# A graph layer's opening reordered: moments first, normalising moved to ScalarE, edge work behind it, gathers released tile by tile

## What was changed

- VectorE computes all the moments first, and the scale and shift of a chunk as soon as its root is there; it normalises only the last chunk itself. ScalarE normalises the first four chunks.
- The stores of the last two chunks are swapped in order.
- VectorE's work on the edge rows comes after its last chunk. TensorE transposes the sources first of all, and the other three lists after the third chunk.
- `aggT` is set by VectorE in place of ScalarE; the last two chunks of it after the first four one-hot matrices.
- GpSimd no longer waits for all 25 transposes before it gathers; gather c waits for the transpose of tile c, whose memory it overwrites. The wait for all five stores stays.
- TensorE starts the first pass without waiting for the edge columns and the flag, which it waits for after k and q of tile 0.
- The weights of the later stages, which were all issued at tile 2 of the first pass, are issued one per tile, those of the graph's MLP first.

```diff
--- before.py
+++ after.py
@@ -169,7 +169,7 @@
 
     S = {n: sem(n) for n in (
         "first_loaded", "rest_loaded", "edges_loaded", "pads", "w_cleared", "consts", "masks", "dve", "src_cast", "edge_rows", "edge_cols", "src_ready", "cols_ready", "flag_ready",
-        "ln_var", "ln_std", "sp_past", "xs_ready", "xs_T", "xT_done", "xn_stored", "eps_ready", "agg_set",
+        "ln_var", "ln_std", "ln_shift", "xs_last", "mlp_loaded", "sp_past", "xs_ready", "xs_T", "xT_done", "xn_stored", "eps_ready", "agg_set",
         "kv_steps", "kv_sums", "pe_kq", "kq_min", "kq_exp", "kq_ready", "kx_acc", "den_sum", "den_ready",
         "onehots", "win_ready", "win_added", "x_summed", "pool_past", "dve_past", "act_past", "pe_past",
         "mT_ready", "m_ready", "mv_ready", "sd_ready", "z1_ready", "zT_ready",
@@ -211,8 +211,8 @@
                  (row_b2[:, :], spread(a["L0_mix_b2"])), (row_gb2[:, :], spread(a["L0_gnn_b2"])))
         for t, v in first:
             sp.dma_start(t, v, allow_slow_non_contiguous=True).then_inc(S["first_loaded"], 16)
-        for c in range(CHUNKS):
-            sp.wait_ge(S["xs_ready"], (c + 1) * NB)
+        for c in (*range(CHUNKS - 2), CHUNKS - 1, CHUNKS - 2):
+            sp.wait_ge(S["xs_last" if c == CHUNKS - 1 else "xs_ready"], NB if c == CHUNKS - 1 else (c + 1) * NB)
             sp.dma_start(xn_rows[c * NB * P:(c + 1) * NB * P, :].rearrange("(j p) d -> p j d", p=P), xs[:, c * NB:(c + 1) * NB, :]).then_inc(S["xn_stored"], 16)
 
     def pool_prologue(pool):
@@ -262,26 +262,37 @@
             act.wait_ge(S["ln_var"], c + 1)
             act.activation(std[:, c * NB:(c + 1) * NB], mv[:, c * NB:(c + 1) * NB, 1], ACT.Sqrt, bias=epsln[:, 0:1]).then_inc(S["ln_std"], 1)
 
+        def normalise(c):
+            act.wait_ge(S["ln_shift"], c + 1)
+            for t in tiles_of(c):
+                act.activation(xs[:, t, :], xres[:, t, :], ACT.Identity, scale=rstd[:, t:t + 1], bias=shift2[:, t:t + 1]).then_inc(S["xs_ready"], 1)
+
         def turn(c):
             for t in tiles_of(c):
                 act.wait_ge(S["xs_T"], t + 1)
                 act.activation(xT[:, :, t * P:(t + 1) * P], halves(T_BANKS[t % 3][:, 0:D]), ACT.Copy).then_inc(S["xT_done"], 1)
-            if c == 0:
-                act.wait_ge(S["eps_ready"], 1)
-            act.wait_ge(S["xT_done"], (c + 1) * NB)
-            act.activation(aggT[:, :, c * NB * P:(c + 1) * NB * P], xT[:, :, c * NB * P:(c + 1) * NB * P], ACT.Copy, scale=eps1[:, 0:1]).then_inc(S["agg_set"], 1)
+
+        def keep_columns(n, t):
+            act.wait_ge(S["edge_cols"], n + 2)
+            act.activation(t[:, :].rearrange("p (g j) -> p j g", j=CH), bank[3 + n][:, 0:NCH].rearrange("p (j g) -> p j g", j=CH), ACT.Copy).then_inc(S["cols_ready"], 1)
 
         root(0)
         act.wait_ge(S["edges_loaded"], 144)
         act.activation(r_src[0:GROUPS, :], r_int[0:GROUPS, 1, :], ACT.Copy).then_inc(S["src_cast"], 1)
-        for c in range(1, CHUNKS):
-            root(c)
-            turn(c - 1)
-            if c == 2:
-                for n, t in enumerate((c_loc, c_w, c_dst)):
-                    act.wait_ge(S["edge_cols"], n + 2)
-                    act.activation(t[:, :].rearrange("p (g j) -> p j g", j=CH), bank[3 + n][:, 0:NCH].rearrange("p (j g) -> p j g", j=CH), ACT.Copy).then_inc(S["cols_ready"], 1)
-        turn(CHUNKS - 1)
+        for c in range(CHUNKS - 1):
+            root(c + 1)
+            normalise(c)
+        for c in range(CHUNKS):
+            turn(c)
+            if c == CHUNKS - 3:
+                keep_columns(0, c_loc)
+                keep_columns(1, c_w)
+        keep_columns(2, c_dst)
+
+    def set_sums(dve, c):
+        nodes = slice(c * NB * P, (c + 1) * NB * P)
+        dve.wait_ge(S["xT_done"], (c + 1) * NB)
+        dve.tensor_scalar(aggT[:, :, nodes], xT[:, :, nodes], eps1[:, 0:1], None, ALU.mult).then_inc(S["agg_set"], 1)
 
     def dve_prologue(dve):
         def moments_of(c):
@@ -293,28 +304,34 @@
                 ins = dve.bn_aggr(mv[:, t, :], stats[:, t, :])
             ins.then_inc(S["ln_var"], 1)
 
-        def normalise(c):
+        def shift_of(c):
+            tiles_ = slice(c * NB, (c + 1) * NB)
             dve.wait_ge(S["ln_std"], c + 1)
-            dve_link(dve, dve.reciprocal(rstd[:, c * NB:(c + 1) * NB], std[:, c * NB:(c + 1) * NB]))
-            for t in tiles_of(c):
-                dve.tensor_scalar(xs[:, t, :], xres[:, t, :], mv[:, t, 0:1], rstd[:, t:t + 1], ALU.subtract, ALU.mult).then_inc(S["xs_ready"], 1)
+            dve_link(dve, dve.reciprocal(rstd[:, tiles_], std[:, tiles_]))
+            dve.scalar_tensor_tensor(out=shift2[:, tiles_], in0=mv[:, tiles_, 0], scalar=-1.0, in1=rstd[:, tiles_], op0=ALU.mult, op1=ALU.mult).then_inc(S["ln_shift"], 1)
 
         dve.memset(r_w[FULL:FULL + 2, :], 0.0).then_inc(S["w_cleared"], 1)
         moments_of(0)
+        for c in range(1, CHUNKS):
+            moments_of(c)
+            shift_of(c - 1)
+        last = slice((CHUNKS - 1) * NB, NT)
+        dve.wait_ge(S["ln_std"], CHUNKS)
+        dve_link(dve, dve.reciprocal(rstd[:, last], std[:, last]))
+        for t in tiles_of(CHUNKS - 1):
+            dve.tensor_scalar(xs[:, t, :], xres[:, t, :], mv[:, t, 0:1], rstd[:, t:t + 1], ALU.subtract, ALU.mult).then_inc(S["xs_last"], 1)
+        dve.wait_ge(S["edge_cols"], 1)
+        dve.tensor_copy(c_src[:, :].rearrange("p (g j) -> p j g", j=CH), bank[2][:, 0:NCH].rearrange("p (j g) -> p j g", j=CH)).then_inc(S["src_ready"], 1)
         dve.wait_ge(S["edges_loaded"], 144)
         g = slice(0, GROUPS)
         dve_link(dve, dve.tensor_copy(r_dst[g, :], r_int[g, 0, :]))
         dve_link(dve, dve.tensor_reduce(r_stat[g, 0:1], r_dst[g, :], AX.X, ALU.min))
         dve_link(dve, dve.tensor_scalar(r_loc[g, :], r_dst[g, :], r_stat[g, 0:1], None, ALU.subtract))
         dve.tensor_reduce(r_stat[g, 1:2], r_loc[g, :], AX.X, ALU.max).then_inc(S["edge_rows"], 1)
-        moments_of(1)
-        normalise(0)
-        moments_of(2)
-        normalise(1)
         dve.wait_ge(S["first_loaded"], 16 * 5)
-        dve.tensor_scalar(eps1[:, :], eps1[:, :], 1.0, None, ALU.add).then_inc(S["eps_ready"], 1)
-        dve.wait_ge(S["edge_cols"], 1)
-        dve.tensor_copy(c_src[:, :].rearrange("p (g j) -> p j g", j=CH), bank[2][:, 0:NCH].rearrange("p (j g) -> p j g", j=CH)).then_inc(S["src_ready"], 1)
+        dve_link(dve, dve.tensor_scalar(eps1[:, :], eps1[:, :], 1.0, None, ALU.add))
+        set_sums(dve, 0)
+        set_sums(dve, 1)
         dve.wait_ge(S["edge_cols"], 5)
         dve.tensor_copy(base[:, 0:GROUPS], bank[6][0:1, 0:GROUPS])
 
@@ -327,43 +344,41 @@
         dve_link(dve, dve.tensor_tensor(far[:, 0:1], far[:, 2:3], far[:, 3:4], ALU.max))
         dve.tensor_copy(flag[:, :], far[:, 0:1])
         dve.tensor_scalar(far[:, 1:2], far[:, 0:1], -1.0, 1.0, ALU.mult, ALU.add).then_inc(S["flag_ready"], 1)
-        for c in range(3, CHUNKS):
-            moments_of(c)
-            normalise(c - 1)
-        normalise(CHUNKS - 1)
+        set_sums(dve, 2)
         dve.tensor_tensor(b2sum[:, :], row_b2[:, :], row_gb2[:, :], ALU.add)
 
     def pe_prologue(pe):
         def turn(c):
             for t in tiles_of(c):
-                pe.wait_ge(S["xs_ready"], t + 1)
+                if t < (CHUNKS - 1) * NB:
+                    pe.wait_ge(S["xs_ready"], t + 1)
+                else:
+                    pe.wait_ge(S["xs_last"], t - (CHUNKS - 1) * NB + 1)
                 if t >= 3:
                     pe.wait_ge(S["xT_done"], t - 2)
                 for h in range(KH):
                     ins = pe.transpose(T_BANKS[t % 3][:, h * P:(h + 1) * P], xs[:, t, h * P:(h + 1) * P], ident[:, :])
                 ins.then_inc(S["xs_T"], 1)
 
-        pe.wait_ge(S["masks"], 1)
-        turn(0)
-        pe.wait_ge(S["src_cast"], 1)
-        pe.wait_ge(S["edge_rows"], 1)
         corner = ident[0:GROUPS, 0:GROUPS]
-        for n, t in enumerate((r_src, r_loc, r_w, r_dst)):
+
+        def edge_turn(n, t):
             for j in range(CH):
                 ins = pe.transpose(bank[2 + n][:, j * GROUPS:(j + 1) * GROUPS], t[0:GROUPS, j * P:(j + 1) * P], corner)
             ins.then_inc(S["edge_cols"], 1)
-        for s in range(2):
-            ins = pe.matmul(bank[6][0:1, s * P:s * P + GROUPS], r_stat[0:GROUPS, s:s + 1], corner, start=True, stop=True)
-        ins.then_inc(S["edge_cols"], 1)
-        for c in range(1, CHUNKS):
+
+        pe.wait_ge(S["masks"], 1)
+        pe.wait_ge(S["src_cast"], 1)
+        edge_turn(0, r_src)
+        for c in range(CHUNKS):
+            if c == CHUNKS - 2:
+                pe.wait_ge(S["edge_rows"], 1)
+                for n, t in ((1, r_loc), (2, r_w), (3, r_dst)):
+                    edge_turn(n, t)
+                for n in range(2):
+                    ins = pe.matmul(bank[6][0:1, n * P:n * P + GROUPS], r_stat[0:GROUPS, n:n + 1], corner, start=True, stop=True)
+                ins.then_inc(S["edge_cols"], 1)
             turn(c)
 
```

(34 more changed lines are left out.)

## The computation

```python
xn = (x - mean(x)) / sqrt(var(x) + 1e-5)                       # per node
# graph branch
agg = segment_sum(edge_weight[:, None] * xn[src], dst, 3125)   # dst is sorted
h = relu(((1 + eps) * xn + agg) @ w1 + b1) @ w2 + b2
# attention branch: q, k, v = xn @ Wq, xn @ Wk, xn @ Wv
K, Q = elu(k) + 1, elu(q) + 1
KV = K^T v (per head); Z = 1 / (Q . sum(K)); msg = layernorm((Q KV Z) @ Wm)
msg = layernorm(relu(concat(xn, msg) @ W1) @ W2)
x = x + h + xn + msg
x = x + moe(layernorm(x))    # 8 experts, the best 2 of each node
```

## The kernel as it stood

| what | before |
|---|---|
| time, median of 3 runs | 848.59 us (847.7 to 848.8) |
| the profiled execution | 844.72 us, span 842.8 us |
| busy: PE / PEld / DVE / ACT / POOL | 732.3 / 678.6 / 542.4 / 250.5 / 504.9 us |
| mean granted clock of TensorE | 0.926 |
| last chain, shares: PE / POOL / DVE / DMA / issue | 68% / 12% / 7% / 5% / 5% |
| clock granted in 45 to 50, 50 to 55, 55 to 60 us | 0.93, 0.50, 0.89 |
| clock granted in 150 to 200, 200 to 250 us | 0.82, 0.97 |
| GpSimd gathers per 50 us between 100 and 500 us | 39 to 41 |

### One profiled run, no edit

How to read it: one execution, slowest core, us unless ns; L and a number is a source line. 1 busy time by engine, 2 the same in 40 slices (tenths; PEclk the granted TensorE clock), 3 DMA queues, 4 the chain that set the end, 5 groups by cost and what they waited for, 6 DMA issues and landing times.

```text
span 842.8 us, 14633 instructions
## 1 busy us (share of the span) xinstructions
PE 732.3 (87%) x5098; PEld 678.6 (81%) x5098; DVE 542.4 (64%) x1407; ACT 250.5 (30%) x685; POOL 504.9 (60%) x533
## 2 busy tenths in 40 slices
PE   2789999889999999999999999816599999999810
PEld 2579999788999999999999999715488888888810
DVE  6746666636656667666675664289677777777627
ACT  2811111111233333333333222442244444333300
POOL 1177777777777777777777777700455555555300
PEclk9989999959999999999999999855799999999955
DMA  8574444533344343445434365630122222222158
GB/s 249 170 242 130 135 126 129 117 107 105 104 118 117 112 118 113 118 116 162 116 111 114 112 206 164 205 121 0 37 77 76 77 76 75 77 76 75 52 189 279
DMA packets 63036, 103.29 MB, mean 123 GB/s; under 512 B 15226, under 2 KB 43855, under 8 KB 62836
## 3 DMA queue, kind: packets, MB, share of 16 engines
q0 software_dynamic: 24192, 66.09, 26.9%
q1 hardware_dynamic: 35186, 32.45, 12.1%
q10 hardware_dynamic: 3586, 3.80, 1.3%
HBM read 85.21 MB, written 17.09 MB: 121 GB/s over the span
## 4 chain that ended last, share of the span: by engine, by line
PE 68%; POOL 12%; DVE 7%; DMA 5%; issue 5%; SPq 2%; ACT 1%; ACTq 0%; POOLq 0%; DVEq 0%
PE bank L1268 16%; PE bank L429 15%; POOL e_w L416 11%; PE bank L542 9%; PE bank L531 4%; PE bank L1325 3%; PE bank L1332 3%; PE bank L448 2%; PE bank L564 2%; PE bank L454 2%; PE bank L476 2%; PE bank L479 2%; PE bank L463 2%; SPq L1434 2%; PE bank L575 2%
## 5 line engine op out<-in xcount | busy, mean ns | idle before, releaser
L416 POOL DMA_INDIRECT e_w<-xn_rows,c_src x392 | 378.0, 964 | 152.8 <-issue 115.8
L429 PEld LDWEIGHTS bank<-spare,e_w 128*128 128x128 f32 x1568 | 193.8, 198 | 18.0 <-issue 13.3
L429 PE MATMUL bank<-spare,e_w 128*128 128x64 f32 x1568 | 193.1, 278 | 12.4 <-DMA e_w<-xn_rows,c_src 12.4
L1289 POOL DMA_INDIRECT aggT<-xn_rows,from_row x56 | 58.5, 1045 | 113.3 <-PE bank L1346 57.2
L614 DVE TENSOR_TENSOR aggT<-aggT,bank 128x128 f32 x98 | 27.7, 283 | 112.1 <-PE bank L429 71.5
L1268 PE MATMUL bank<-xT_parts,aggT_parts 128*128 x224 | 84.4, 387 | 2.3 <-DVE aggT_parts L1384 2.2
L1365 ACT ACTIVATE aggT<-bank,e_b 128x128 f32<-128x128 f32 x224 | 60.8, 383 | 85.2 <-PE bank L1332 85.2
L1295 POOL DMA_INDIRECT expert_results<-aggT,to_row x56 | 55.5, 990 | 34.3 <-DVE aggT L1395 26.1
L1268 PE MATMUL bank<-mix_w_parts,aggT_parts 128*128 x224 | 74.1, 342 | 0.0
L1382 DVE CAST aggT_parts<-aggT 128x256 fp32r<-128x256 f32 (+1 forms) x112 | 39.6, 354 | 37.7 <-ACT aggT L1365 31.9
L542 PE MATMUL bank<-xT,mix_w 128*128 128x128 f32 x400 | 61.7, 277 | 0.0
(11 more groups left out here) (221 smaller groups left out, 1348.3 us busy)
## 6 DMA issues: line engine op xcount, KB each, us to landing
e_w<-xn_rows,c_src POOLq DMA_INDIRECT x392, 2.8
q_w<-in_L_ffn_W SPq DMA_DIRECT2D x4, 1024.0 KB, 6.1
e_w<-in_L_ffn_W SPq DMA_DIRECT2D x4, 1024.0 KB, 5.8
xn_rows<-e_w SPq DMA_DIRECT2D x5, 640.0 KB, 3.3
q_w<-xn_rows SPq DMA_DIRECT2D x25, 128.0 KB, 2.3
xn_rows<-q_w SPq DMA_DIRECT2D x25, 128.0 KB
xres<-in_x SPq DMA_DIRECT2D x4, 640.0 KB, 8.8
e_w<-expert_results SPq DMA_DIRECT2D x5, 512.0 KB, 6.7
```

The source lines that it names most:

```text
L416: pool.indirect_dma_start(out=ring[c % RING], out_offset=None, in_=xn_rows[:, :], in_offset=bass.IndirectOffsetOnAxis(ap=c_src[:, c:c + 1] ...
L429: ins = pe.matmul(win(g)[:, m * WIN:(m + 1) * WIN], ring[s][:, m * P:(m + 1) * P], onehot[:, g % HOTS, j, :], start=(j == 0 and m == 0), s ...
L1289: pool.indirect_dma_start(out=xg[:, b, :], out_offset=None, in_=xn2_rows[:, :], in_offset=bass.IndirectOffsetOnAxis(ap=from_row[:, 2 * i + ...
```

## Measured

New time over old: 0.9919, so faster.

| | before | after |
|---|---|---|
| median of 5 runs | 848.59 us (846.11 to 849.01) | 839.32 us (838.36 to 842.07) |
| the profiled execution, and its span | 844.72, 842.8 us | 840.85, 839.0 us |
| mean granted clock | 0.926 | 0.926 |

The ratio is 0.9919, with a 95% interval from 0.9896 to 0.9941: faster, though by less than 1%: 6.9 us at the ratio (848.59 x 0.0081 = 6.9), 9.3 us between the medians. The two profiled executions lie only 3.9 us apart; the one of before was faster than all five timed runs beside it, so the traces are used here for what starts when, and the ratios for the time.

What follows compares the result with a forecast made beforehand. TensorE and GpSimd's gathers were taken to carry the kernel up to about 537 us, nearly in step. TensorE gains about 10 us, the gathers 11.5; the smaller carries: 848.6 - 10 = 838.6 us, between 833 and 844.

Steps and rivals of the forecast that it cites:

- the gathers run without a pause: GpSimd's 392 gathers: 964 ns each plus 0.3 us of issue, about 491 us, with only 3.4 us of idle time lost otherwise.
- the fast end of the range: A gain up to the gathers' 11.5 + 3.4 us, if the slice at half clock near 170 us vanishes.
- TensorE gains about 10 us, the gathers 11.5; the smaller carries: Both engines start the graph stage earlier and run nearly in step, so TensorE's 10 us sets the gain.
- The gathers' gain of 11.5 us: Opening: last normalised chunk at 20.6 us, stores ending at 25.5 us, so gathers begin some 11.5 us earlier.
- With the crowded landing goes the idle time and the half clock: TensorE's first edge group: the 6.76 us gather landing disappears; start 42 instead of 48.77 us, duration 1.73 instead of 3.19.
- The rival way to a slower end: The two passes wait in more places, one more 21 us slice at half clock: some 12 us, about 851; slower 0.05.

## Afterwards

### Why the prediction was right in its time and wrong in what carries it

**The main cause.** The kernel is faster, 848.59 to 839.32 us, because the 392 indirect gathers on GpSimd begin 9 us earlier (28.99 instead of 37.95 us). They run without a pause, at 1.25 us each, so the last one also begins earlier (528.78 instead of 534.13 us), and TensorE ends its last group behind it in both kernels: that group starts 6.7 us after its first gather before the change and 7.5 us after it now. In between TensorE keeps the lead with which the gathers let it in, 7.03 us at the 25th group and 6.67 us at the 93rd; of it 4.65 us is left at the 98th. With the gathers alone held back until all tiles are transposed, 6.06 us later, the gain fell from 0.81% to 0.21% (ratio 0.9979, 0.9964 to 0.9994); with TensorE alone held up for 4.9 us the gain stayed whole (0.9918, 0.9895 to 0.9941). The gathers that were held back also brought a stretch at half clock, which put TensorE's fifth group 4.45 us later; but with three writes of aggT (the sums that the gathered rows are added to) moved to ScalarE that group was 3.97 us late, at half clock too, and the gain was whole (0.9911).

**The time.** 838.6 us was forecast, between 833 and 844; 839.32 was measured. The hit is closer than the evidence: 10 us of gain was forecast, and the ratio gives 6.9 us here and 7.7 us in a second measurement of the same two kernels (0.9909, 0.9892 to 0.9925).

**That the gathers run without a pause: right, and more so than was said.** It was read from one row: of GpSimd's 152.8 us of idle time at the gathers all but 3.4 us was issue and the wait at the start. The 3.4 us is no loss either: it is 11 gaps of 0.3 us, as long as every other, which the profile puts down to TensorE because a group of its ended in them. So there was nothing to win there, and the fast end of the range, which added it, had no ground. (The whole stream takes 496 us from first to last start; the "about 491 us" was added up too low.) The row alone gives the answer: an earlier first gather is a faster kernel.

**"TensorE gains about 10 us, the gathers 11.5; the smaller carries": the step that failed.** The prediction took both engines to run nearly in step, so that the later of the two starts would set the time. TensorE's start was forecast well: first group at 42 us (40.89), second at 46.5 (45.30), full clock, 10.6 us ahead at the fifth group. But it carries nothing. Before the change TensorE began its first group 10.8 us after the first gather, at half clock, and had still caught up with the gathers by the 21st group: in the traces of both kernels and of six variants that group starts 7.2 to 8.1 us behind its own first gather, though the first groups spread over 8.3 us. I had taken the chain of the opening, which in the kernel before ran through TensorE's first pass, as proof that its start mattered. It joins GpSimd at 130.10 us, and the rows there (start, us, engine, line, operation, tiles, count, idle before) show that no gather had waited for TensorE:

```profile
127.54 0.95 POOL L416 DMA_INDIRECT e_w<-xn_rows,c_src  x1 [0.30 <-issue]
128.80 1.00 POOL L416 DMA_INDIRECT e_w<-xn_rows,c_src  x1 [0.31 <-issue]
130.10 1.15 POOL L416 DMA_INDIRECT e_w<-xn_rows,c_src  x1 [0.30 <-PE bank L429]
```

A group of TensorE's ended at 129.88 us, within the usual 0.30 us gap, and so the chain went over to it. By the program this gather, the 73rd, waits for TensorE's 11th group, whose buffers it fills again, and that one had ended at about 99.9 us. The chain passes between the two engines in the same way near 480 us in both kernels.

**The gathers' gain of 11.5 us: 2.5 us too large.** They began 8.96 us earlier. ScalarE normalises a tile in 0.51 us (2.57 us for five), where I had taken 0.41 from its copies out of PSUM; VectorE stood idle for 1.57 us at the second chunk, whose rows landed only at 9.9 us. The last tile was normalised at 22.9 instead of 20.6 us, and the last store was in at about 28.1 instead of 25.5 us. A further 2.07 us was lost by the 17th gather (lead 6.89 us), because single gathers took 2.29, 1.38 and 1.19 us while VectorE wrote aggT and built one-hots beside them. With three of those writes on ScalarE the 17th gather stood 1.28 us earlier; with the writes left and all the weights loaded together it stood there as well, so not all of that is the writes'. That the time came out so near was luck: TensorE's 10 us, which does not count, happened to stand close to the gathers' 7 to 9 us, which does. Taking the gathers' own 11.5 us would have given 837.1 us, by the right path and further off.

**"With the crowded landing goes the idle time and the half clock": right in the trace, worth nothing.** In the kernel after the clock was granted at 1.00 from 45 to 60 us, where it had been 0.93, 0.50 and 0.89. But the kernel before with only its weights loaded one per tile started its first group 4.2 us earlier and took 847.71 against 846.84 us (ratio 1.0008, 0.9994 to 1.0023); and the kernel after with its weights together again ran at 0.9905. In that last kernel the loads are issued from 29.5 us on and keep the transfers at their full rate until about 44 us, so they were not out of the way when TensorE wanted its first rows at 40.5 us; TensorE waited 0.7 us at most for any rows up to 120 us, where the kernel before had waited 3.84 us for its first. Why the landing of the rows was late only in the kernel before is not shown.

**Which parts of the change matter.** The release of the gathers tile by tile is worth 6.06 us of the 8.96 (about 5 us in time), but only since the stores have been brought forward (before the change the gathers waited for the last store, at 37.05 us, and not for a transpose). What brought the stores forward (the moments first, ScalarE normalising, the edge work behind it, the two last stores swapped) was not taken apart. The order of the weights is worth nothing. TensorE's earlier start is worth nothing as far as it was tried: 4.2 us more of it in the kernel before, by the weights alone, gained nothing, and 3.6 us less at the first group of the kernel after cost nothing.

**The rival way to a slower end** (one more stretch at half clock, 851 us) did not come. The stretch of 17.1 us at half clock near 170 us, which I said might vanish, stayed: it began at 172.1 us before and at 165.1 us after.

**What stays open.** The gathers' lead shrinks further along the stage, from 6.89 us at the 17th to 5.35 us at the last in one profile of the kernel after and to 2.35 us in another, as single gathers take 1.0 to 1.2 instead of 0.95 us (busy 378.0 us before, 381.6 and 384.2 after). Of the 63 gathers over 1.0 us in the kernel after, 35 lie beside VectorE's one-hot builds, and only 96 of the other 329; but this part was not isolated. The traces also show less than the times: the last gather starts 5.35 us earlier and the span is 3.8 us shorter, where the ratio says 6.9 us. Nor is it known why the profiled execution of before was faster than the five timed beside it.

### What to carry to other kernels

Where an engine feeds a long stage without a pause, its first start goes into the kernel's time, and letting the engine that it feeds begin earlier is worth nothing as long as that one still catches up before the end. Where the chain of one stretch passes from one engine to another, compare the gap there with the usual gap of that engine: if it is no longer, nothing was waited for. To see which of two nearly equal resources sets the end, delay each alone by a few microseconds: one run each settles what sums cannot. What is moved to VectorE beside indirect gathers may be paid for on GpSimd.

### What the runs showed of the hardware

- An indirect gather of 128 rows normally holds GpSimd for 0.95 us and the next begins 0.30 us later. Beside VectorE's 128x1280 write from SBUF to SBUF (0.86 us, TENSOR_SCALAR) and the two-input operations behind it one took 2.29 us. In the kernel after with all weights loaded together the same write began 0.65 us before the third gather and took 0.99 us, and the gather took 1.16 us. The Trainium skill, page "SBUF — State Buffer", section "Who interferes with whom", says that VectorE in a two-port mode and GpSimd exclude each other, and counts tensor_scalar among the operations that can enter it; the trace agrees, since with those writes on ScalarE the 1.38 and 1.19 us gathers fell to 0.95 us. The 1.50 us gather that remained had only two-input TENSOR_TENSORs beside it. That section says that these contend with an instruction of GpSimd that reads SBUF, and infers that they do not stall descriptor generation; a gather here also takes its row numbers from SBUF, so the 1.50 us does not decide between the two, and the two gathers behind it met the same operations at 0.95 us.
- TensorE's clock fell to 0.50 after it had waited for its first rows (2.80 us in the kernel before with the weights spread, 3.84 us in the kernel before), and stayed at 1.00 where the waits ahead of the first group were 1.72 us (the kernel after) and 1.84 us (all weights together). In the kernel after with its aggT writes on ScalarE the wait was 2.9 us, and with its gathers held back there were two, of 1.75 and 0.53 us; in both the clock fell again. The kernel with those writes on ScalarE was none the slower for its half clock (ratio to before 0.9911, the kernel after 0.9919).
